# Full-row matmuls, six more split slots, and work moved within the tail of a recommender tower

## What was changed

The remainder multiplies all 128 rows with weights that are zero outside the step's own 32; eight such tiles are made on VectorE in step 2. The dense inputs and their weights are padded with zero rows from the host to 128 and loaded in step 14. In steps 14 and 15 all slots but the first two are split; the high and low parts of their weights are made in steps 11 and 12. The parts of the first block move by one to a few slots, its last product (y) to the end, the second block's dense matmuls and layer 2 of step 14 behind the last slot, and the last hid2 is shared between ScalarE and VectorE. One store writes all of y. Left out below: tile declarations, aliases, waits that only rename, and the host's padding.

```diff
+ALL_SPLIT_FROM, LATE_HI_STEP, LATE_LO_STEP = 14, 11, 12
+OWN_STEP, DENSE_STEP = 2, 14
...
-LAST_DENSE = (NQ - 1, 6)
-TO_HID1, TO_HID2, TO_Y = [(13, 9), (14, 1), (14, 2), (14, 3)], (15, 3), (15, 5)
-HID1_OUT, HID2_OUT, Y_OUT = {(14, 3): (0, 1), (14, 7): (2, 3)}, (15, 6), (15, 7)
+TO_HID1, TO_HID2 = [(14, 1), (14, 2), (14, 3), (14, 4)], (15, 3)
+HID1_OUT, HID2_OUT = {(14, 5): (0, 1), (14, 7): (2, 3)}, (15, 6)
...
-        self.split = maker == "split"
         self.step, self.at = step, at
+        self.late = step >= ALL_SPLIT_FROM and self.u >= 1 and self.half == 0
+        self.split = self.late or maker == "split"
...
+                if q == DENSE_STEP:
+                    sp.wait_ge(main_done, last_of("L0", NQ - 1).n)
+                    sp.dma_start(wtd, wtd_d).then_inc(dense_loaded, 16)
+                    sp.wait_ge(pxlo_ready, px_unit(NQ - 1) + 1)
+                    sp.dma_start(denseT, dense_ctx).then_inc(dense_loaded, 16)
...
-            for blk, (first, end) in enumerate(MLP_BLOCKS):
-                sp.wait_ge(y_copied, blk + 1)
-                sp.dma_start(out[first:end, :].rearrange("n o -> o n"), y[:, first:end]).then_inc(stored, 16)
-            sp.wait_ge(stored, 16 * len(MLP_BLOCKS))
+            sp.wait_ge(y_first_copied, 1)
+            sp.wait_ge(y_copied, 1)
+            sp.dma_start(out.rearrange("n o -> o n"), y).then_inc(stored, 16)
...
+                if q == OWN_STEP:
+                    dve.wait_ge(ones_loaded, 16)
+                    dve.wait_ge(w_low_rows, 2)
+                    for to, of in ((own_mix, w0x_low[:, 1, :]), (own_hi, W0xhi[:, 1, :].bitcast(F32))):
+                        nc.vector.tensor_tensor(to[:, :, :], of.unsqueeze(1).broadcast_to([128, QUAD, 128]),
+                                                ones[:, :].unsqueeze(2).broadcast_to([128, QUAD, 128]),
+                                                ALU.mult).then_inc(own_made, 1)
+                if q == LATE_LO_STEP:
+                    dve.wait_ge(late_hi_made, 1)
+                    nc.vector.tensor_tensor(late_lo[:, :, :], late_w, late_hi[:, :, :].bitcast(F32),
+                                            ALU.subtract).then_inc(late_lo_made, 1)
...
+            first, end = MLP_BLOCKS[1]
+            dve.wait_ge(hid2_done, 4)
+            nc.vector.tensor_scalar(hid2[:, 1, first:end], hid2_psum(1, 1), bt2[:, 1:2], 0.0,
+                                    ALU.add, ALU.max).then_inc(hid2_by_dve, 1)
+            dve.wait_ge(y_done, 1)
+            nc.vector.tensor_copy(y[:, 0:first], pM[0:1, 0, 0:first]).then_inc(y_first_copied, 1)
...
-                if q >= 1:
+                if q + 1 == NQ:
+                    act.wait_ge(h1lo_ready, q)
+                elif q >= 1:
                     act.wait_ge(v_done, q)
...
+                if q == LATE_HI_STEP:
+                    act.wait_ge(w1f_loaded, 16)
+                    nc.scalar.copy(late_hi[:, :, :], late_w).then_inc(late_hi_made, 1)
...
-                    hi_w, lo_w = W1hi[:, split, :], W1lo[:, split, :]
+                    if x.late:
+                        pe.wait_ge(late_lo_made, 1)
+                        hi_w, lo_w = (late[:, first - 2:first, :] for late in (late_hi, late_lo))
+                    else:
+                        hi_w, lo_w = W1hi[:, split, :], W1lo[:, split, :]
...
-                rows, n = (slice(0, 128), 0) if q < QUAD else (slice(F * (q % QUAD), F * (q % QUAD) + F), 1)
-                nc.tensor.matmul(acc, W0xmix[rows, n, :], PXhi[rows, r, :], start=False, stop=False)
-                nc.tensor.matmul(acc, W0xhi[rows, n, :], PXlo[rows, r, :], start=False, stop=True).then_inc(z0_done, 1)
+                mix_w, hi_w = W0xmix[:, :], W0xhi[:, 0, :]
+                if q >= QUAD:
+                    if q == QUAD:
+                        pe.wait_ge(own_made, 2)
+                    mix_w, hi_w = own_mix[:, q % QUAD, :], own_hi[:, q % QUAD, :]
+                nc.tensor.matmul(acc, mix_w, PXhi[:, r, :], start=False, stop=False)
+                nc.tensor.matmul(acc, hi_w, PXlo[:, r, :], start=False, stop=True).then_inc(z0_done, 1)
...
                 else:
 
+                    layer2(NQ - 2)
+                    pe.wait_ge(z0_read, NQ)
+                    pe.wait_ge(hid2_act, 2)
+                    dense(0)
                     layer2(NQ - 1)
+                    dense(1)
+                    dense(2)
+                    dense(3)
+                    layer2_sum(quads.stop - 1)
                     pe.wait_ge(direct_used, end // SB)
-                    features(0)
-                    features(1)
-                    layer2_sum(quads.stop - 1)
-                    features(2)
-                    features(3)
+                    for m in range(HID1 // 128):
+                        features(m)
                     pe.wait_ge(z2_ready, REP * quads.stop)
                     for m in range(HID1 // 128):
                         layer2_sums(m)
-
-            def last_dense():
-                first, end = MLP_BLOCKS[1]
-                pe.wait_ge(z0_read, NQ)
-                pe.wait_ge(y_copied, 1)
-                for m in range(HID1 // 128):
-                    nc.tensor.matmul(hid1_psum(1, m), wtd[:, 128 * m:128 * m + 128], denseT[:, first:end],
-                                     start=True, stop=False)
 
...
+                if blk == 0:
+                    pe.wait_ge(hid2_act, 2)
                 for k in range(HID2 // 128):
-                    pe.wait_ge(hid2_act, 2 * blk + (k + 1 if blk else 2))
-                    last = nc.tensor.matmul(pM[0:1, 0, 0:end - first], wt3[:, k, :], hid2[:, k, first:end],
+                    if blk == 1:
+                        pe.wait_ge(*((hid2_act, 3), (hid2_by_dve, 1))[k])
+                    last = nc.tensor.matmul(pM[0:1, blk, 0:end - first], wt3[:, k, :], hid2[:, k, first:end],
...
-                    if q >= 1 and x.at == (AT_V if q < NQ - 1 else AT_LAST_V):
+                    if q >= 1 and x.at == AT_V and q < NQ - 1:
                         if q == 1:
                             pe.wait_ge(w_lo, 3)
                         layer2(q - 1)
-                    if (q, x.at) == LAST_DENSE:
-                        last_dense()
                     if q >= QUAD and (q % QUAD, x.at) == Z2_SUM:
                         layer2_sum(q // QUAD - 1)
                     if (q, x.at) in TO_HID1:
                         to_hid1(0, TO_HID1.index((q, x.at)))
                     if (q, x.at) == TO_HID2:
                         to_hid2(0)
-                    if (q, x.at) == TO_Y:
-                        to_y(0)
             to_hid1(1)
             to_hid2(1)
+            to_y(0)
             to_y(1)
```

More of the change, by code:

```diff
@@ L60 @@
 AT_H1LO, AT_DIRECT = 7, 7
-AT_V, AT_LAST_V = 7, 6
+AT_V = 7
 LAST_Z2_BY_ACT, LAST_Z2_BY_DVE = (0, 1), (2, 3)
@@ L149, in build @@
 def build(nc, table, ids, dense_ctx, w0_d, w0x_d, w1_d, w2_d, bias_d, ones_d,
-          W_top1, b_top1, W_top2, b_top2, W_top3, out):
+          W_top1, wtd_d, b_top1, W_top2, b_top2, W_top3, out):
     ctx = ExitStack()
@@ L192, in build @@
         feat = sb("feat", [128, B])
-        w0x = sb("w0x", [128, 2, 4, 128])
-        w0x_sum, w0x_low = sb("w0x_sum", [128, 4, 128]), sb("w0x_low", [128, 2, 128])
-        W0xhi, W0xmix = sb("W0xhi", [128, 4, 128], F32R), sb("W0xmix", [128, 2, 128], F32R)
+        W0xhi, W0xmix = sb("W0xhi", [128, 4, 128], F32R), sb("W0xmix", [128, 128], F32R)
+        own_hi, own_mix = sb("own_hi", [128, QUAD, 128], F32R), sb("own_mix", [128, QUAD, 128], F32R)
         W0f, W1f = sb("W0f", [128, W0_TILES, 128]), sb("W1f", [128, W1_TILES, 128])
@@ L205, in build @@
         W2f = sb("W2f", [H, 128])
+        late_hi, late_lo = sb("late_hi", [128, 6, 128], F32R), sb("late_lo", [128, 6, 128], F32R)
+        late_w = W1f[:, 2:8, :]
         wt1, wtz = sb("wt1", [128, HID1]), sb("wtz", [128, HID1])
-        wtd, denseT = hT_rows[H:H + DENSE, 0:HID1], h1f_rows[H:H + DENSE, 0:B]
+        wtd, denseT = W0f[:, :, :].rearrange("p t n -> p (t n)"), PX[:, 0:B]
+        w0x_sum = wt1[:, :].rearrange("p (t n) -> p t n", n=128)
+        w0x_low = wtz[:, 0:2 * 128].rearrange("p (t n) -> p t n", n=128)
         wt2, wt3 = sb("wt2", [128, HID1 // 128, HID2]), sb("wt3", [128, HID2 // 128, 1])
+        w0x_flat = wt2[:, :, :].rearrange("p k n -> p (k n)")
+        w0x = w0x_flat.rearrange("p (t f n) -> p t f n", t=2, n=128)
         bt1, bt2 = sb("bt1", [128, HID1 // 128]), sb("bt2", [128, HID2 // 128])
@@ L248, in build @@
         y_done, y_copied, stored = sem("y_done"), sem("y_copied"), sem("stored")
-        TOP_LOADS = 8
+        own_made, dense_loaded = sem("own_made"), sem("dense_loaded")
+        late_hi_made, late_lo_made = sem("late_hi_made"), sem("late_lo_made")
+        hid2_by_dve, y_first_copied = sem("hid2_by_dve"), sem("y_first_copied")
+        TOP_LOADS = 6
         def gathered(q):
@@ L335, in load_top @@
                           (wtz[:, :], W_top1[128:129, :].broadcast_to([128, HID1])),
```

(35 more changed lines are left out.)

## The computation

```python
def _cin(x, Ws, bs):
    B, F, D = x.shape
    h = x
    ...
        z = jnp.einsum('bhd,bmd,ohm->bod', h, x, W.reshape(O, H, F))
        z = jax.nn.relu(z + b[None, :, None])
        if i < n_layers - 1:
            half = O // 2
            h, direct = (z[:, :half, :], z[:, half:, :])
        else:
            direct = z
        directs.append(direct)
    out = jnp.concatenate(directs, axis=1)
    return jnp.sum(out, axis=-1)
...
z = _L0_rec_ref(e, L0_rec_W0, L0_rec_b0, L0_rec_W1, L0_rec_b1, L0_rec_W2, L0_rec_b2)
z = z.reshape(z.shape[0], -1)
h = jnp.concatenate([z, dense_ctx], axis=1)
h = jnp.maximum(h @ W_top1 + b_top1, 0.0)
h = jnp.maximum(h @ W_top2 + b_top2, 0.0)
y = h @ W_top3
```

## Baseline

| what | value |
|---|---|
| time, median of 3 runs | 353.29 us (lowest 352.18) |
| the profiled execution's own time | 352.55 us |
| its span on the slowest core (core 5); fastest core | 350.6 us; 344.1 us |
| busy: PE / DVE / ACT / POOL | 318.8 / 273.9 / 117.8 / 83.7 us |
| chain that ended last | PE 41%, DVE 31%, issue 10%, DMA 10% |
| products (L420), DVE | 128 + 32 of 1219 ns |
| low parts (L430), DVE | 48 of 1219 ns |
| last matmuls of the last slot (L689) | begin 338.41 us, 0.63 us |
| granted clock, 342 to 350.6 us | 0.66 |

### One profiled run, no edit

The page is one execution under the profiler, slowest core; times in us unless marked ns, Lnnn a source line. Parts: engine busy times, 40 slices in busy tenths (PEclk is TensorE's granted clock), DMA queues, the critical chain, the costliest instruction groups (busy, mean ns, idle before and its releaser), DMA issues.

```text
span 350.6 us, 2989 instructions; the slowest of 8 cores (344.1 to 350.6 us)
## 1 busy us (share of the span) xinstructions
PE 318.8 (91%) x940; PEld 171.0 (49%) x940; DVE 273.9 (78%) x267; ACT 117.8 (34%) x166; POOL 83.7 (24%) x68
## 2 busy tenths in 40 slices
PE   1906675999999999999999999999999999999987
PEld 0402232546455455564554555555454546565746
DVE  1121749999898989898989899898989898979410
ACT  1012111252516161626142424443242425264112
POOL 2736256834424343334150000000000000000000
PEclk9967896999999999999999999999999999999996
DMA  7578776885647484848393829271627341120000
GB/s 184 134 191 216 233 252 224 234 238 176 216 167 219 123 270 128 265 115 274 115 300 90 270 80 287 60 259 65 217 94 229 98 141 31 13 47 2 0 0 0
DMA packets 23379, 54.85 MB, mean 156 GB/s; under 512 B 5475, under 2 KB 11188, under 8 KB 19396
## 3 DMA queue, kind: packets, MB, share of 16 engines
q1 hardware_dynamic: 15284, 42.63, 39.2%
q10 hardware_dynamic: 6032, 10.98, 10.0%
q0 software_dynamic: 2048, 1.05, 2.6%
HBM read 44.16 MB, written 2.10 MB: 132 GB/s over the span
## 4 chain that ended last, share of the span: by engine, by line
PE 41%; DVE 31%; issue 10%; DMA 10%; ACT 3%; SPq 2%; ACTq 1%; DVEq 1%
PE pz L694 25%; DVE P L420 19%; DVE Plo L430 8%; DMA x_scratch<-XG 5%; PE pz L689 4%; DMA xrot<-x_scratch 3%; PE pz L685 3%; PE pz L686 3%; DMA w0x<-in_w0x 2%; DVE h L458 1%; ACT h1f_rows L581 1%; ACT h L580 1%; PE pz L784 1%; ACTq L261 1%; SPq L261 1%
## 5 line engine op out<-in xcount | busy, mean ns | idle before, releaser
L420 DVE TENSOR_TENSOR P<-xrot,hrep 128x1024 f32<-128x1024 f32 x128 | 151.8, 1219 | 0.5 <-DMA hrep<-hT_rows 0.5
L694 PE MATMUL pz<-P,W1f 128*128 128x512 f32 x320 | 147.1, 598 | 1.8 <-DVE P L420 1.8
L387 POOL DMA_INDIRECT XG<-in_table,ids_t x64 | 83.5, 1304 | 100.5 <-DVE P L420 87.8
L545 ACT CAST Phi<-P 128x1024 fp32r<-128x1024 f32 x48 | 50.3, 1047 | 149.8 <-DVE P L420 146.9
L694 PEld LDWEIGHTS pz<-P,W1f 128*128 128x128 f32 x320 | 59.9, 191 | 69.2 <-issue 66.2
L694 PE MATMUL pz<-P,W0f 128*128 128x512 f32 x128 | 66.0, 644 | 12.1 <-DVE P L420 12.1
L430 DVE TENSOR_TENSOR Plo<-P,Phi 128x1024 fp32r<-128x1024 f32 x48 | 58.5, 1219 | 6.7 <-ACT Phi L545 6.7
L420 DVE TENSOR_TENSOR P<-xrot,xrep 128x1024 f32<-128x1024 f32 x32 | 38.9, 1219 | 25.7 <-DMA xrot<-x_scratch 25.7
L685 PE MATMUL pz<-Phi,W1lo 128*128 128x512 f32 x96 | 55.6, 580 | 0.0
L694 PEld LDWEIGHTS pz<-P,W0f 128*128 128x128 f32 x128 | 26.1, 205 | 35.5 <-issue 19.6
L689 PE MATMUL pz<-Plo,W1hi 128*128 128x512 f32 x96 | 31.5, 410 | 7.5 <-DVE Plo L430 7.5
(11 more groups left out here) (62 smaller groups left out, 139.0 us busy)
## 6 DMA issues: line engine op xcount, KB each, us to landing
xrot<-x_scratch SPq DMA_DIRECT2D x30, 1024.0 KB, 6.0
hrep<-hT_rows ACTq DMA_DIRECT2D x32, 256.0 KB
xrep<-x_scratch SPq DMA_DIRECT2D x16, 256.0 KB
x_scratch<-XG SPq DMA_DIRECT2D x58, 32.0 KB
xrot<-x_scratch SPq DMA_DIRECT2D x2, 768.0 KB
W1f<-in_w ACTq DMA_DIRECT2D x1, 1024.0 KB
XG<-in_table,ids_t POOLq DMA_INDIRECT x64
XQ<-x_scratch SPq DMA_DIRECT2D x16, 64.0 KB
```

Source lines behind the costliest of these rows:

```text
L387: nc.gpsimd.indirect_dma_start(XG[:, q % XG_RING, D * g:D * g + D], None, table, bass.IndirectOffsetOnAxis(ap=idx[:, n:n + 1], axis=0)).th ...
L420: nc.vector.tensor_tensor(P[:, ring % P_RING, :, :], pair, other.unsqueeze(1).broadcast_to([128, 2, T]), ALU.mult).then_inc(made, 1)
L545: nc.scalar.copy(Phi[:, (x.part - 1) % PART_RING, :, :], whole).then_inc(hi_ready, 1)
L694: last = nc.tensor.matmul(acc, full_w[:, t, :], P[:, (x.n - 1) % P_RING, t, :], start=opens and t == 0, stop=closes and t == 1)
```

## A guess before measuring

VectorE was taken to set the pace until about 300 us and, with its added work, the last slot's end: 1.3 us earlier, 0.3 lost behind, 1.0 off the span plus a little more. Forecast 351.8 us, range 348.5 to 354.3.

## On the chip

Change in run time: -0.42%.

The change takes 351.26 us (median of 20 runs, 348.62 to 353.28) against 352.88 us before; the ratio is 0.9958 with a 95% interval of 0.9939 to 0.9977. It is faster by 1.5 us (352.88 x 0.0042), a little beyond the measurement's uncertainty. Ratios leave disturbed executions out, the medians don't. The kernel before was measured anew beside each set of experiments (medians 352.88, 352.47 for the first four and 352.02 us for the last two), so times of different sets are better compared by their ratios.

The account below looks back on a forecast made before the run.

Parts of the forecast that it names:

- Until about 300 us VectorE sets the pace, and what TensorE gains there only becomes waiting: Ahead of the tail: VectorE busy 18.59 of 20 us, TensorE nearly as full, so gaps closed on TensorE there gain nothing.
- A remainder on 32 rows shows a gap of 0.37 us before it and 0.36 behind it; twelve give some 7 us: TensorE at the remainder matmuls: twelve would give some 7 us, but only waiting where VectorE sets the pace.
- Six splits save TensorE 1.9 us: Slots in the tail: a whole slot costs TensorE 1.72 us, a split one 1.40, so six more save 1.9.
- VectorE pays 2.2 us for the weights' copies: Weight copies in step 2 and late low weights in step 12: about 2.2 us straight on VectorE's path.
- The last slot's matmuls end 1.3 us earlier: End of the last slot's matmuls on the timeline: 337.6 us against 338.9 before, 1.3 us earlier.
- the sum: VectorE's tail: work for 328 plus 6.9 plus 2.2 gives 337.1, and 0.5 for the last matmuls 337.6 us.
- the 6.9 forecast: VectorE's cost of six more low parts in the tail, at about 1.15 us each back to back: 6.9 us.
- VectorE and ScalarE stall at every handover, and the end comes 2 us later: Rival: high and low parts handed over twelve slots in a row, ending at 355 us; no separate chance given.
- Behind that the end gets 0.3 us longer: Behind the last slot: four feature matmuls instead of two, first block's y ahead, partly paid by shared hid2; about 0.3 us.
- some allowance: Beyond the 1.0 us off the span, a little more if VectorE absorbs some of its additions.

## Afterwards

### Why the prediction was right, and where its terms were off

The main cause of the measured outcome: in the last two steps TensorE set the end, and the change takes work and gaps off it there. The time from VectorE's sum of the direct features of step 12 to the end of the last slot's matmuls was 46.15 us, all of it with TensorE busy. With only the moves in the tail it fell to 44.2 us; with the dense matmuls on 128 rows as well to 42.7; with everything to 41.7. Those two parts alone take 349.44 us (ratio 0.9917 to 0.9964). Of these 4.45 us only 1.5 arrive: the weights' copies for the remainder and for the splits cost 1.4 and 0.8 us on VectorE, which sets the pace ahead of the tail, and the end behind the last slot got 0.8 us longer.

- *Until about 300 us VectorE sets the pace, and what TensorE gains there only becomes waiting.* Right. From the sum of step 1 to that of step 12 the kernel takes 199.2 us with the remainder on 128 rows and 199.2 us with it on 32.
- *A remainder on 32 rows shows a gap of 0.37 us before it and 0.36 behind it; twelve give some 7 us.* There is a gap, but it was read too large: both figures are idle time of the weight load, which overlaps the matmuls (and twelve times their sum would be 8.8 us, not 7). At the matmuls a remainder costs 0.39 us, 1.52 against 1.13 us from the last matmul ahead of it to the second behind it, or 4.7 us for twelve. Nothing in the forecast hung on this, as it all falls where VectorE sets the pace.
- *Gaps at the dense matmuls.* The prediction named none, though these matmuls stand on 16 rows where TensorE sets the end: they were worth 1.55 us, a term that it left out. With 16 rows the first pair of matmuls and the first on 128 rows behind it take 0.52 us each instead of 0.33. The Trainium skill, page "TensorEngine Tiling (Array Packing)", section "Key Properties", says that a change of the tiling mode drains TensorE. The trace agrees in that the extra time stands at both changes of rows; that a drain is what takes it, no run shows.
- *Six splits save TensorE 1.9 us.* This term was mis-sized. Added alone to the kernel before they brought 0.85 us there, since TensorE then waits for low parts; on top of the rest of the change 0.3 us. The price per slot was read rightly, 1.72 us whole and 1.40 split. The Trainium skill, page "FP8 and Floating Point Precision", section "TensorE Precision Notes", has true float32 as four passes through the array. The trace agrees nearly: a float32 tile takes 0.86 us, a float32r matmul 0.23.
- *VectorE pays 2.2 us for the weights' copies.* Right in sum: 1.4 ahead of the sum of step 1 and 0.8 behind it.
- *The last slot's matmuls end 1.3 us earlier.* The direction was right, the size was too small. Measured is 4.45 - 0.8 - 1.4 = 2.2 us. VectorE does set this end, as forecast, though by less: TensorE idles only 0.7 us between the sum of step 12 and the last slot's end. VectorE got through the tail quicker than the sum had it: this time would have been 42.5 us by it and was 41.7. The sum took off VectorE's wait of 4.72 us ahead of the last low part, but kept the 2.1 us that it idled otherwise, nearly all of it in this wait of the kernel before:

```profile
310.30 1.23 DVE L430 TENSOR_TENSOR Plo<-P,Phi 128x1024 fp32r<-128x1024 f32 x1 [1.97 <-ACT Phi L545]
```

- In the changed kernel VectorE idles 0.9 us in all from the sum of step 12 to its last low part, 1.2 us less than the sum kept. The low parts cost 0.3 us less than the 6.9 forecast. The last matmul ends 1.06 us behind the last low part and not 0.5, which takes 0.6 back.
- *VectorE and ScalarE stall at every handover, and the end comes 2 us later.* This rival did not come, with 0.9 us of idle time on VectorE. A trace of it is in the kernel with the six splits alone, where one such wait costs TensorE about 0.8 us.
- *Behind that the end gets 0.3 us longer.* Mis-sized as well: 0.8 us, from 12.2 to 13.1 on the mean of the cores. The four feature matmuls cost only 0.1, as the matmuls behind them begin 4.70 us after the last slot's end instead of 4.59 (cores at the full clock). The rest is put down to the first block's y, which stands directly ahead of the second's: with the tail's order put back alone the mean is 12.4 us.
- The terms for the last slot's end and for what stands behind it err in opposite directions, a gain of 0.9 and a loss of 0.5 us too little. So the net came close, partly by luck: 1.0 us off the span was forecast, and 1.5 off the time with some allowance; 1.4 by the stretches between these marks and 1.5 by the times were measured.

What stays open: by the stretches between these marks the kernel with the remainder on 32 rows should be 1.3 us under the change, and the medians say 1.9; without the six splits it is 0.3 us by the stretches and 1.4 by the medians. Where the rest comes from, if it is more than scatter between sets of runs, isn't known.

### What to carry to other kernels

Price a saving on the engine that ends last in that very stretch: the same kind of gap was worth nothing over twelve steps of the middle and 0.39 us each between the last slots. When a change buys one engine's time with another's, ask where the other one pays. Setup work of 1 to 2 us placed on the pacing engine is paid in full, though the engine it serves sits waiting. Idle time of the weight load isn't idle time of TensorE: gaps are priced from matmul start to matmul start, here 0.39 us where the weight load showed 0.73. And when cores differ ahead of the first step, compare from mark to mark in the timeline: the stretches between marks agreed to 0.2 us over eight cores where the spans scattered by up to 10.

### What the runs showed of the hardware

Two things had not been expected. The first is how exactly the cores repeat: 198.4 us from step 1 to step 12 on all eight, with DMA, five engines and shared memory at work. The second is what the clock does to the last 14 us. The windows of core 3 after (the number behind the five busy times is the granted clock; from 324 to 336 us it was 1.00):

```profile
336.00:342.00 6.00, 5.83 (x33) 4.96 (x33) 1.78 (x4) 2.08 (x6) 0.00 (x0) 0.80 0.00 0
342.00:349.20 7.20, 5.35 (x25) 4.17 (x24) 0.63 (x2) 0.90 (x4) 0.00 (x0) 0.50 0.00 0
```

Behind the last slot come short matmuls with waits between them, and the clock falls to 0.50, its 1.2 GHz level. Where it falls differs by core, and the chain shows its price. Core 3, then core 5 of the same execution:

```profile
342.14 3.41 PE pz L826 x16
345.55 1.81 PE pM L838 x8
```

```profile
341.13 2.83 PE pz L826 x16
343.96 1.81 PE pM L838 x8
```

The sixteen matmuls of hid2 take 3.41 us on the core whose clock had fallen before them and 2.83 where it fell among them. The whole stretch behind the last slot's end lasts 14.0 and 12.3 us. In the kernel before it was 11.6 to 13.2, so the scatter of this stretch, much of it by where the clock falls, is as large as the whole gain of the change. The last row of both fences is the two y's together, 1.81 us at the lower clock on either core. In the kernel before the first block's y alone took 0.74 us at the full clock, between the last slots. Moved behind them, it stands where matmuls are dearest.
